# Three stages of a four-layer model rescheduled: layer 0's mixing, layer 0's experts and layer 1's mixing

### Which function is being tuned?

```python
x = x + jnp.tanh(g_xattn[0]) * _L0_xattn_ref(_layernorm(x), ctx, ctx)
x = x + jnp.tanh(g_ffn[0])   * _L0_ffn_ref(_layernorm(x), ...)
x = x + jnp.tanh(g_xattn[1]) * _L1_xattn_ref(_layernorm(x), ctx, ...)

def _L0_xattn_ref(q, k, v):            # k = v = context; decayed running sum over a sequence of 64
    step: r = 0.9 * r + k_t * v_t
    return q * rs

def _L0_ffn_ref(x, ...):               # attention, then 8 experts, each token to one of them
    y1 = _ln(x + _mha(x, ...), ln1_g, ln1_b)
    # _moe: gate_val * ((y1 @ w1[e] + b1[e]) @ w2[e] + b2[e]), zero beyond the expert's capacity
    return _ln(y1 + _moe(y1, ...), ln2_g, ln2_b)

def _L1_xattn_ref(hc, hq, w_sim, b_sim, W_qv, b_qv):     # hq = context
    Sim = (hc @ w1)[:, :, None] + (hq @ w2)[:, None, :] + einsum('bid,bjd->bij', hc * w3, hq) + b_sim
    hq_hat = softmax(Sim, 2) @ hq
    hc_bar = softmax(max(Sim, 2), 1) @ hc
    return concat([hc, hq_hat, hc * hq_hat, hc * hc_bar]) @ W_qv + b_qv
```

### Which lines change?

- Layer 0's mixing: the loops are written out. All loads of x are issued with a semaphore each, and the context has six buffers. ScalarE squares a group before it waits for the output of two groups earlier. Normalising and scaling become two VectorE operations per tile, (x - mean) * r and then * gain + x, with gain = rstd * tanh(g) from GpSimd.
- Layer 0's experts: VectorE sums experts 0 to 3 and starts from y1. ScalarE scales experts 4 to 7 out of PSUM, GpSimd adds these four, and VectorE adds their sum at the end. The bias goes into PSUM by a bf16 product of three rows of ones with the bias split in three bf16 parts. Transposed weights, the starting products and GpSimd's gain and shift go away; the last normalisation is two VectorE operations per tile.
- Layer 1's mixing: written out without loops, four context buffers instead of two, one semaphore per group of x, and the transfer of the next stage's weights starts at group 4 instead of 1.

```diff
+def straight_on(front, main, lag):
+    front(0, 0)
+    for i in range(GROUPS + lag):
+        main(i, i % 2, lambda *parts: None)

 def l0_mix(chip):
+    RING = 6
             @block.sync
+                for g in range(GROUPS):
+                    sp.dma_start(x_all[:, of_group(g), :], x_dram[:, of_group(g), :]).then_inc(x_in[g], DMA)
+                    reuse(sp, kv_done, g - RING + 1)
+                    sp.dma_start(ctx[:, g % RING], ctx_dram[:, of_group(g), :]).then_inc(ctx_in[g % RING], DMA)
             @block.scalar
+                for g in range(GROUPS + 2):
+                    if g < GROUPS:
+                        square(g)
+                    if g >= 2:
+                        store(g - 2)
             @block.vector
+                def mix(g):
+                    v.wait_ge(r_done, g + 1)
+                    for t in range(G):
+                        v.scalar_tensor_tensor(out=scaled[:, g % 3, t, :], in0=x_all[:, g * G + t, :],
+                                               scalar=mv[:, g % 2, t, 0:1], in1=bank[g % 4][:, t * D:(t + 1) * D],
+                                               op0=ALU.subtract, op1=ALU.mult).then_inc(scaled_done, 1)
...
+                spread(0)
+                for g in range(GROUPS):
+                    if g + 1 < GROUPS:
+                        spread(g + 1)
+                    mix(g)

 def l0_experts(chip, y1_all, weight, w12, b12):
             @block.gpsimd
+                def add_late(n):
...
+                    pool.tensor_tensor(pair_sum[:, :, :], scaled[:, n % 2, 0:2], scaled[:, n % 2, 2:4], ALU.add)\
+                        .then_inc(summed, 1)
+                    pool.wait_ge(summed, n + 1)
+                    reuse(pool, whole, n - 3)
+                    pool.tensor_tensor(late[:, n % 4], pair_sum[:, 0], pair_sum[:, 1], ALU.add).then_inc(late_done, 1)
             @block.tensor
+                for n in range(TILES):
...
                     for half in range(2):
+                        out = bank[n % 4 * 2 + half][:, :]
+                        if n >= 4 and half == 0:
+                            pe.wait_ge(used, used_after(n - 4, HALF - 1))
+                        if n >= 4 and half == 1:
+                            pe.wait_ge(scaled_done, (n - 3) * HALF)
+                        pe.matmul(out, tile, w12[:, half * HALF:(half + 1) * HALF, :].rearrange("p e d -> p (e d)"),
+                                  start=True, stop=False)
...
+                        pe.matmul(out, ones[:, :], b_rows[:, half * HALF * D:(half + 1) * HALF * D],
+                                  start=False, stop=True).then_inc(made, 1)
             @block.scalar
+                for n in range(TILES):
+                    act.wait_ge(made, 2 * n + 2)
+                    reuse(act, summed, n - 1)
+                    for k in range(HALF):
+                        act.activation(scaled[:, n % 2, k], bank[n % 4 * 2 + 1][:, k * D:(k + 1) * D], ACT.Identity,
+                                       scale=weight[:, n, HALF + k:HALF + k + 1]).then_inc(scaled_done, 1)
             @block.vector
+                def finish(p):
+                    for n in (2 * p, 2 * p + 1):
+                        g, t = divmod(n, G)
+                        v.wait_ge(used, used_after(n, HALF - 1))
+                        v.wait_ge(late_done, n + 1)
+                        v.tensor_tensor(acc[:, g % 2, t, :], acc[:, g % 2, t, :], late[:, n % 4], ALU.add).then_inc(whole, 1)
...
+                for g in range(GROUPS + 1):
+                    if g < GROUPS:
+                        accumulate(2 * g, range(HALF))
+                    if g:
+                        finish(2 * g - 1)
+                        stats(g - 1)
+                    if g < GROUPS:
+                        accumulate(2 * g + 1, range(HALF))
+                    if g:
+                        add_to_x(g - 1)
+                    if g < GROUPS:
+                        finish(2 * g)

 def l1_mix(chip, ahead):
+        R = 4
+        ctx, ctx_t = ph.sb("ctx", [P, R, G, D]), ph.sb("ctx_t", [P, R, N])
                 def load_ctx(i, h):
+                    reuse(sp, hq_done, i - R + 1)
+                    sp.dma_start(ctx_t[:, i % R], ctx_t_dram[:, bass.ds(i, 1), :].rearrange("p a n -> p (a n)"))\
+                        .then_inc(ctx_in[i % R], DMA)
+                    sp.dma_start(ctx[:, i % R], group_of(ctx_dram, i)).then_inc(ctx_in[i % R], DMA)
-                over_lagging(front, main, v, 3)
+                straight_on(front, main, 3)
```

More of the change, by code:

```diff
@@ L259, in l0_mix @@
     nc, dram, x_all, bank = chip.nc, chip.dram, chip.x_all, chip.bank
+    RING = 6
     with Phase(chip, "l0mix") as ph:
-        ln = LayerNorm(ph, "ln")
         powers = ph.sb("powers", [P, P])
[L263 to L274, removed]
+        ctx, kv = ph.sb("ctx", [P, RING, G, D]), ph.sb("kv", [P, 2, N])
+        stats, mv = ph.sb("stats", [P, 2, G, 6]), ph.sb("mv", [P, 2, G, 2])
+        var_eps, rstd, gain = ph.sb("var_eps", [P, G]), ph.sb("rstd", [P, G]), ph.sb("gain", [P, 2, G])
+        scaled, x_out = ph.sb("scaled", [P, 3, G, D]), ph.sb("x_out", [P, 4, G, D])
+        w_in, kv_done, r_done = ph.sem("w_in"), ph.sem("kv"), ph.sem("r")
+        x_in = [ph.sem(f"x_in{g}") for g in range(GROUPS)]
+        ctx_in = [ph.sem(f"ctx_in{k}") for k in range(RING)]
+        stored = [ph.sem(f"stored{k}") for k in range(4)]
+        stats_done, var_done, eps_added, rstd_done = ph.sem("stats"), ph.sem("var"), ph.sem("eps"), ph.sem("rstd")
+        gain_done, scaled_done, out_done = ph.sem("gain"), ph.sem("scaled"), ph.sem("out")
+        rows = lambda name: dram[name].rearrange("(n p) d -> p n d", p=P)
+        x_dram, ctx_dram, x1_dram = rows("x"), rows("ctx"), rows("x1")
         tanh_g = chip.tanh_g[:, 0:1]
+        of_group = lambda g: slice(g * G, (g + 1) * G)
         with nc.Block() as block:
@@ L288, in _, with square @@
             @block.scalar
             def _(act):
[L290 to L293, removed]
+                def square(g):
+                    act.wait_ge(ctx_in[g % RING], (g // RING + 1) * DMA)
+                    reuse(act, r_done, g - 1)
+                    act.activation(kv[:, g % 2], ctx[:, g % RING].rearrange("p t d -> p (t d)"), ACT.Square)\
@@ L294, in step, with store @@
                         .then_inc(kv_done, 1)
[L295 to L299, removed]
+                def store(g):
+                    act.wait_ge(out_done, (g + 1) * G)
+                    act.dma_start(x1_dram[:, of_group(g), :], x_out[:, g % 4]).then_inc(stored[g % 4], DMA)
@@ L301, in _ @@
+                for g in range(GROUPS + 2):
[3 more added lines that the diff above has]
+                        store(g - 2)
+                for k in range(4):
+                    act.wait_ge(stored[k], GROUPS // 4 * DMA)
             @block.gpsimd
             def _(pool):
-                each_group(lambda i, h: ln.pool_rstd(pool, i), pool)
+                for g in range(GROUPS):
+                    pool.wait_ge(var_done, (g + 1) * G)
+                    pool.tensor_scalar(var_eps[:, :], mv[:, g % 2, :, 1], LN_EPS, None, ALU.add).then_inc(eps_added, 1)
+                    pool.wait_ge(eps_added, g + 1)
+                    pool.tensor_tensor(rstd[:, :], var_eps[:, :], chip.neg_half[:, :], ALU.pow).then_inc(rstd_done, 1)
+                    pool.wait_ge(rstd_done, g + 1)
+                    reuse(pool, out_done, (g - 1) * G)
+                    pool.tensor_scalar(gain[:, g % 2], rstd[:, :], tanh_g, None, ALU.mult).then_inc(gain_done, 1)
@@ L307, in _ @@
                 pe.wait_ge(w_in, DMA)
[L309 to L313, removed]
+                for g in range(GROUPS):
+                    pe.wait_ge(kv_done, g + 1)
+                    reuse(pe, scaled_done, (g - 3) * G)
+                    pe.matmul(bank[g % 4][:, :], powers[:, :], kv[:, g % 2], start=True, stop=True).then_inc(r_done, 1)
@@ L315, in _ @@
             @block.vector
             def _(v):
[L317 to L332, removed]
@@ L333, in _, with spread @@
-                over_groups(front, main, v)
+                def spread(g):
+                    v.wait_ge(x_in[g], DMA)
+                    for t in range(G):
+                        v.bn_stats(stats[:, g % 2, t, :], x_all[:, g * G + t, :]).then_inc(stats_done, 1)
+                    for t in range(G):
+                        v.wait_ge(stats_done, g * G + t + 1)
+                        v.bn_aggr(mv[:, g % 2, t, :], stats[:, g % 2, t, :]).then_inc(var_done, 1)
+                def mix(g):
+                    v.wait_ge(r_done, g + 1)
+                    for t in range(G):
+                        v.scalar_tensor_tensor(out=scaled[:, g % 3, t, :], in0=x_all[:, g * G + t, :],
+                                               scalar=mv[:, g % 2, t, 0:1], in1=bank[g % 4][:, t * D:(t + 1) * D],
+                                               op0=ALU.subtract, op1=ALU.mult).then_inc(scaled_done, 1)
```

(168 more changed lines are left out.)

59 lines of the change are left out of this document (11 added, 48 removed).

### What does the profiler show before the change?

The page is one execution under the profiler, slowest core; times in us unless marked ns, Lnnn a source line. Parts: engine busy times, 40 slices in busy tenths (PEclk is TensorE's granted clock), DMA queues, the critical chain, the costliest instruction groups (busy, mean ns, idle before and its releaser), DMA issues. The chain is left out here.

```text
span 3041.0 us, 63854 instructions
## 1 busy us (share of the span) xinstructions
PE 2387.3 (79%) x21496; PEld 1901.5 (63%) x21496; DVE 1973.2 (65%) x6380; ACT 1351.5 (44%) x2285; POOL 1203.5 (40%) x1253
## 2 busy tenths in 40 slices
PE   3588788858869999999968888709995688878776
PEld 0355554357758877887746666509995366667655
DVE  6588668857657677766748888730002588874588
ACT  1366400022256656665637655403442466654332
POOL 2355312310045554555421244562332566635611
PEclk9988799958889999999979988759997799988888
DMA  4400001131100000000020010012222111100001
GB/s 141 143 15 18 27 30 41 35 123 62 35 1 1 1 1 0 0 0 1 1 82 13 21 33 30 28 46 65 71 71 62 46 37 42 35 2 10 6 21 35
DMA packets 125750, 108.95 MB, mean 36 GB/s; under 512 B 15388, under 2 KB 105654, under 8 KB 124600
## 3 DMA queue, kind: packets, MB, share of 16 engines
q1 hardware_dynamic: 106552, 80.51, 8.6%
q0 software_dynamic: 8192, 16.79, 1.9%
q10 hardware_dynamic: 10752, 8.39, 0.8%
HBM read 70.52 MB, written 35.13 MB: 35 GB/s over the span
## 5 line engine op out<-in xcount | busy, mean ns | idle before, releaser
L1346 POOL TENSOR_TENSOR l1ffn_hid<-l1ffn_act 128x512 f32<-128x512 f32 x256 | 330.6, 1294 | 341.0 <-ACT l1ffn_act L1487 312.2
L1628 DVE SCALAR_TENSOR_TENSOR l1ffn_acc<-bank,l1ffn_w,l1ffn_acc 128x128 f32<-128x128 f32 x960 | 269.4, 343 | 150.0 <-PE bank L1431 142.7
L1431 PEld LDWEIGHTS bank<-l_w_ahead,l1ffn_hid 128*128 128x128 f32 x2048 | 264.8, 191 | 67.8 <-issue 49.4
L1431 PE MATMUL bank<-l_w_ahead,l1ffn_hid 128*128 128x128 f32 x2048 | 271.7, 276 | 36.9 <-DVE l1ffn_acc L1628 36.4
L1484 ACT ACTIVATE l1ffn_act<-scores,l1ffn_b 128x512 f32<-128x512 f32 x256 | 176.3, 689 | 202.7 <-PE scores L214 202.5
L2719 DVE COPY l2ffn_y<-bank 128x512 f32<-128x512 f32 x34 | 23.5, 692 | 243.2 <-PE bank L2624 243.2
L2340 DVE TENSOR_REDUCE l_top<-scores 128x16 f32<-128x1024 f32 x128 | 155.3, 1213 | 33.9 <-PE scores L2171 32.6
L2272 ACT ACTIVATE l_probs_t<-bank 128x512 f32<-128x512 f32 x256 | 139.1, 596 | 82.7 <-PE bank L229 82.7
L212 PE MATMUL scores<-l1ffn_z_high,l1ffn_w_high 128*128 128x512 f32 x384 | 173.5, 452 | 0.0
L2343 DVE TENSOR_TENSOR l_probs<-scores,l_top 128x1024 f32<-128x1024 f32 x128 | 156.8, 1225 | 13.0
L2591 POOL COPY l2ffn_w_now<-l_w_ahead 128x512 f32 x136 | 83.5, 614 | 189.0 <-PE scores L2614 180.7
(11 more groups left out here) (436 smaller groups left out, 6140.1 us busy)
## 6 DMA issues: line engine op xcount, KB each, us to landing
l2ffn_xs<-scratch_l_in SPq DMA_DIRECT2D x136, 64.0 KB, 1.8
scratch_l_out<-l2ffn_y SPq DMA_DIRECT2D x34, 256.0 KB, 2.3
x_all<-scratch_x SPq DMA_DIRECT2D x32, 256.0 KB, 3.8
l_ctx_t<-in_ctx_t SPq DMA_DIRECT2D x32, 256.0 KB, 3.0
l_w_ahead<-in_l_w SPq DMA_DIRECT2D x3, 2048.0 KB, 11.9
x_all<-in_x SPq DMA_DIRECT2D x16, 256.0 KB, 2.9
l0mix_ctx<-in_ctx SPq DMA_DIRECT2D x16, 256.0 KB, 3.3
scratch_x<-l0mix_x_out ACTq DMA_DIRECT2D x16, 256.0 KB, 2.3
```

Source lines behind the costliest of these rows:

```text
L1346: pool.tensor_tensor(hid[:, e % K], act1[:, e % K], act3[:, e % K], ALU.mult)\
L1431: mm = pe.matmul(bank[5 + k][:, t * D:(t + 1) * D], hid[:, e % K, t * P:(t + 1) * P], w2[:, e, :], start=True, stop=True)
L1628: mm = v.scalar_tensor_tensor(out=acc[:, t, :], in0=y, scalar=w[:, h, t, e:e + 1], in1=before, op0=ALU.mult, op1=ALU.add)
```

### How long did it take before?

| | us |
|---|---|
| median of 3 runs (lowest to highest) | 3044.91 (3034.79 to 3055.03) |
| the profiled execution: own time, span | 3042.79, 3041.0 |
| mean granted TensorE clock | 0.892 |

### What did the forecast say?

Three stages, each bound differently: a loop through three engines, TensorE in the experts, then VectorE's order once transfer waits go. Gains 20 + 44 + 22 = 86 us take 3045 to about 2960 us, between 2925 and 3005.

### What happened to the run time?

The kernel now needs 2.8% less time.

| | before | after |
|---|---|---|
| median of 8 runs, us | 3043.04 (3034.79 to 3055.03) | 2958.88 (2953.79 to 2962.57) |
| ratio, 95% interval | | 0.9724 (0.9706 to 0.9742) |
| span of the profiled execution, us | 3041.0 | 2957.8 |
| mean granted TensorE clock | 0.892 | 0.882 |

The account below looks back on a forecast made before the run.

Parts of the forecast that it names:

- a loop through three engines: Layer 0's mixing: squares wait for the output, TensorE for the squares, VectorE 1.12 us for TensorE; about 5.2 us a group.
- the length of VectorE's work: Layer 0's mixing: with squares two groups ahead, VectorE's own work is left, 3.8 to 4.0 us a group; about 20 us gained.
- the slow case: Layer 0's experts: busier TensorE granted half the clock; stage 320 us, kernel about 3120 us; slower given 0.03.
- TensorE's length: Layer 0's experts: TensorE binds at 155 us or so instead of 202, with 126.1 us of expert products kept.
- GpSimd's additions, 115 us: Layer 0's experts: GpSimd's additions, scaled from 1.27 us for 128x512, come to about 115 us and stay hidden.
- slower start: Layer 0's experts: a slower start of the stage takes back 3 us, leaving about 44 us gained.
- right wait: Layer 1's mixing: TensorE's 23.3 us wait for the context's transfer and VectorE's 15.3 us for scores go with four buffers.
- the gain per group: Layer 1's mixing: about 1.4 us less per group, 22 us in all.
- VectorE's order binds now: Layer 1's mixing: once four buffers remove the waits, VectorE's order is the limit; 22 us gained.
- Unchanged code: Everything outside the three touched stages should keep its time: 0 us.

### Why the total came out, and its terms did not

**The main cause.** The change saves 84 us. In the two mixing stages it breaks a wait: layer 0's ScalarE no longer squares only after the output (34 us), and layer 1's TensorE no longer waits for the context's transfer (26 us). In layer 0's experts it takes work off TensorE and VectorE, so that only TensorE's products are left to bind (31 us; which of the edits there brought how much, no run separates). 8 us appear as lost in unchanged code. The forecast of 2960 us met the measured 2958.9 us by luck: errors of +14, -13, +4 and -8 us cancelled.

**Layer 0's mixing: right mechanism, gain under-sized (20 forecast, 34 measured).** The forecast named a loop through three engines: ScalarE squares after the output, TensorE multiplies for 2.08 us, VectorE waits. That holds: with only ScalarE's order put back, the kernel took 2994.05 us, the stage ended at 99.8 us instead of 62.9, and a group took 5.46 us, against 5.24 before the change and 3.11 with it. The step that failed is the length of VectorE's work, forecast at 3.8 to 4.0 us a group; it is 3.11. Two things went wrong. The operations that the forecast names add up to only 3.45 to 3.65 us, and the rest has no source; no such time appears in the trace. And the rows' durations overlap: the timeline gives 0.87, 0.37, 1.09 and 1.14 us, 3.47 in all, but from start to start the four sets of operations take 0.78, 0.28, 1.00 and 1.05 us. With the measured length the same sum is 16 x (5.24 - 3.11) = 34 us.

**Layer 0's experts: the right engine, the wrong length (44 forecast, 31 measured).** TensorE binds the stage, as forecast. It was granted the full clock there (1.00 from 400 to 520 us), so the slow case that the forecast names, half the clock in a busier stage, did not come. (Its 320 us for the stage are low too: 128 x (2.08 + 0.52) is 333 us.) The step that failed is TensorE's length, forecast at 155 us from f32 products that keep their 126.1 us and bias products at a quarter of one each, 30 us. TensorE needed 128 x (1.06 + 0.31) = 175 us, about 136 for the f32 products and 40 for the bias products. An f32 product takes 0.86 us when another f32 product of 128 rows follows and 1.06 us when the three-row bias product does. With both bias products of a tile put first, a tile took 2.45 us on TensorE instead of 2.74, and without bias products the f32 products stood 0.86 us apart.

The old trace already had such a handover: where biases and residuals were set up, f32 products of 8 and of 128 rows took turns, 0.42 us from start to start. In layer 1's mixing, f32 products of 128 rows and the same 128 columns stand 0.22 us apart. The granted clock is 1.00 in both places, and right behind the turns four f32 products of 512 columns run within 3.60 us, at the pace of 0.86 us each.

```profile
437.11 0.49 PE L890 MATMUL bank<-ident,l0moe_y_t 128*128 128x128 f32 x2
437.53 0.48 PE L889 MATMUL bank<-l_b,l0moe_w_t 8*128 8x128 f32 x2
```
```profile
700.29 0.39 PE L1124 MATMUL bank<-l1mix_wqv,l1mix_hq_t 128*128 128x128 f32 x2
700.51 0.39 PE L1124 MATMUL bank<-l1mix_wqv,l1mix_ehq_t 128*128 128x128 f32 x2
```

So it needs no change of type; whether the type adds to it no run here separates. Nor is adding into a sum that is already in PSUM the price, for the products 0.22 us apart do that too. The weight loads differ beside the gap: at each change of rows the load of the next product's weights starts with that product (both at 437.11 us), between products of 128 rows it starts 0.11 us ahead (700.40 for 700.51 us). The Trainium skill, TensorEngine Tiling (Array Packing), "Key Properties", says that a change of the tiling mode, and not only of the tile, drains the engine. If a product of 3 rows counts as another mode than one of 128, these rows agree; no run here shows the mode itself.

A second limit hid behind the first. With the bias products first, the stage's sums went only from 179.5 to 177.3 us, for VectorE was then busy 119.62 of 120 us: two of its passes took 1.96 and 2.88 us instead of 1.13 beside GpSimd's additions. With those additions alone taken out the sums took 178.3 us, with both 161.8 us. The forecast took GpSimd's additions, 115 us, as hidden; in the changed kernel as it stands that is right to 1.2 us, but only because TensorE is slower still. Their size was off as well: scaled from 1.27 us for 128x512, the two of a tile (128x256 and 128x128) are 0.95 us, and 64 x 0.95 + 16 x 1.27 = 81 us; they were busy for 123 us, as the 128x256 additions took 1.12 us in the mean instead of 0.64.

The forecast's 3 us for a slower start were wrong too: from the stage's first transfer to the first weighted sum it took 6.4 us, against 12.1 before, as the transposes, the starting products and two copies that stood there before (395.4 to 403.2 us) have gone. The stage's end, after the last addition, is 3.7 us shorter.

**Layer 1's mixing: right wait, four us under-sized (22 forecast, 26 measured).** TensorE waited 23.3 us for the context's transfer and VectorE 15.3 us for the scores behind it; after the change 2.2 us of VectorE's wait are left. With two buffers and all else as changed, the stage took 219.7 us against 218.6 before and 192.3 after. So the gain hangs on the buffers, and writing the loops out brings none by itself. The term that was mis-sized is the gain per group, forecast at 1.4 us: VectorE's first step on a group's scores came every 11.41 us before (631.7 to 802.8 us, 16 groups) and every 9.83 us after (568.2 to 715.7), 1.57 us less. That VectorE's order binds now, as the forecast has it, is not shown: from 580 to 720 us TensorE is busy for 128.8 of 140 us and VectorE for 119.5, so neither is full.

**Unchanged code: 0 forecast, 8 us lost in the profiled pair.** The attention and routing took 297.0 us in the trace after, and 294.0 to 294.7 us in the six other traces with the same code; the rest of the kernel took 2211.3 us against 2204.9 before, and 2207.1 to 2210.6 us in the six. So a part of it differs from one execution to the next. What keeps the rest at 2 us or more over the one trace of before stays open.

### What carries over to other kernels?

Where no engine of a stage is full, look for the loop through the engines and move the step that closes it: here putting two ScalarE steps back in their old order cost 37 us of the stage, and with the loop closed VectorE's fewer operations brought nothing. Size the new limit from start to start, not by adding the durations of rows, and price a small product by what it does to the neighbour that hands over to it: group products of one shape. When two engines are within a few per cent of each other, test the removals together as well as apart; each alone showed 1 to 2 us here, both together 18 us.

### What did the runs show of the hardware?

VectorE and GpSimd hold each other up. In the kernel after it was GpSimd that waited, whose addition of 128x256 took 0.72 us while VectorE's operations read PSUM with one input, and 2.39 us when it started during VectorE's two passes (the timeline of GpSimd):

```profile
441.04 0.72 POOL L909 TENSOR_TENSOR l0moe_pair_sum<-l0moe_scaled 128x256 f32<-128x256 f32 x1
...
443.79 2.39 POOL L909 TENSOR_TENSOR l0moe_pair_sum<-l0moe_scaled 128x256 f32<-128x256 f32 x1 [1.49 <-ACT l0moe_scaled L953]
```

With the bias products first, GpSimd was already adding (from 440.79 us) when VectorE's first pass started at 441.23 us, and the pass was the one stretched, to 1.96 us instead of 1.13; the next one took 2.88 us. The Trainium skill, SBUF — State Buffer, "Who interferes with whom", says that a VectorE instruction with two SBUF inputs and a GpSimd instruction that reads SBUF contend, and that the order of issue decides which of them blocks. The traces agree: the stretched passes read two SBUF tensors, and both cases, 2.39 and 2.88 us, occur.

The recorded clock and the pace of the products do not always go together. In layer 0's mixing of the kernel after, a lone f32 product of 512 columns took 1.12 us where the records grant the clock 1.00, its level of 2.4 GHz, and 2.07 or 2.08 us from 24 us on, where they grant 0.50, its level of 1.2 GHz:

```profile
18.01 1.12 PE L331 MATMUL scores<-l0mix_kv,l0mix_powers 128*128 128x512 f32 x2 [1.08 <-ACT l0mix_kv L299]
...
24.24 2.08 PE L331 MATMUL scores<-l0mix_kv,l0mix_powers 128*128 128x512 f32 x2 [2.00 <-ACT l0mix_kv L299]
```

In the kernel before, every such product took 2.05 to 2.08 us although the records grant 1.00 throughout that stage, and so did the first product of the kernel after, 2.05 us at 9.44 us. The pace says the lower level there. Why the record says otherwise at the start of a trace stays open.
